# GpSimd splits the weights behind the first layernorm's operations, and two normalisations take two per-row scalars

**Trace summary.** How to read it: one execution, slowest core, us unless ns; L and a number is a source line. 1 busy time by engine, 2 the same in 40 slices (tenths; PEclk the granted TensorE clock), 3 DMA queues, 4 the chain that set the end, 5 groups by cost and what they waited for, 6 DMA issues and landing times.

```text
span 465.5 us, 12494 instructions
## 1 busy us (share of the span) xinstructions
PE 393.8 (85%) x4014; PEld 329.3 (71%) x4014; DVE 299.8 (64%) x808; ACT 222.8 (48%) x576; POOL 216.4 (46%) x252
## 2 busy tenths in 40 slices
PE   7888899888988899889997868999999999998300
PEld 5666667666776667667776757999988999887200
DVE  2636877778667877788764268666666566655166
ACT  2224356544664356544544274788445555544200
POOL 1135567565766567665554200777214444333300
PEclk9989999999999999999999997999999999999755
DMA  7910213151141420500000000223323333332396
GB/s 183 328 64 13 57 46 104 56 147 46 18 140 55 129 58 14 145 11 0 13 1 2 2 0 1 103 102 107 97 59 115 114 114 114 113 95 89 98 283 218
DMA packets 30583, 40.21 MB, mean 86 GB/s; under 512 B 6354, under 2 KB 23634, under 8 KB 30546
## 3 DMA queue, kind: packets, MB, share of 16 engines
q1 hardware_dynamic: 24210, 27.56, 20.9%
q0 software_dynamic: 3456, 9.46, 5.7%
q10 hardware_dynamic: 2880, 2.69, 1.8%
HBM read 22.88 MB, written 16.81 MB: 85 GB/s over the span
## 4 chain that ended last, share of the span: by engine, by line
PE 52%; DVE 18%; issue 12%; DMA 7%; ACT 2%; POOL 2%; DVEq 1%; POOLq 0%; SPq 0%; ACTq 0%
PE ps L761 22%; PE ps L524 5%; DVE smax L1252 4%; PE ps L640 4%; DMA y_rows<-e_y,out_row 4%; PE ps L627 3%; DMA yg<-y_rows 3%; PE ps L602 3%; PE ps L533 2%; PE ps L571 2%; PE ps L856 2%; DVE xn L1239 2%; PE ps L841 2%; DVE kv_bd L1202 1%; PE ps L515 1%
## 5 line engine op out<-in xcount | busy, mean ns | idle before, releaser
L495 POOL DMA_INDIRECT y_rows<-e_y,out_row x40 | 38.4, 959 | 69.6 <-ACT e_y L1110 32.7
L761 PE MATMUL ps<-w_hi,xh 128*128 (+1 forms) x144 | 49.8, 346 | 9.4 <-DVE xl L1363 5.8
L436 POOL TENSOR_TENSOR sc<-sc,smax 128x1024 f32<-128x1024 f32 x16 | 32.7, 2041 | 43.3 <-DVE smax L1252 43.3
L761 PE MATMUL ps<-w_hi,xl 128*128 (+1 forms) x144 | 47.3, 328 | 0.0
L761 PE MATMUL ps<-w_lo,xh 128*128 (+1 forms) x144 | 47.0, 327 | 0.0
L487 POOL DMA_INDIRECT xs_rows<-x_send,pos x32 | 30.9, 966 | 29.8 <-DVE pos L1462 20.4
L681 PE MATMUL ps<-zeros 128*128 128x256 f32 x142 | 40.2, 416 | 4.2 <-DVE key_off L1297 2.9
L429 POOL TENSOR_TENSOR bias_t<-alibi,key_off 128x1024 f32<-128x1024 f32 x16 | 37.8, 2364 | 0.0
L761 PEld LDWEIGHTS ps<-w_hi,xh 128*128 128x128 f32 x144 | 27.4, 190 | 13.6 <-issue 6.4
L402 POOL TENSOR_TENSOR st<-mv,eps 128x1 f32<-128x1 f32 x32 | 6.1, 190 | 59.9 <-DVE mv L1164 30.7
L681 PEld LDWEIGHTS ps<-zeros 128*128 128x128 f32 x142 | 26.4, 201 | 7.9 <-issue 3.1
(11 more groups left out here) (178 smaller groups left out, 1143.8 us busy)
## 6 DMA issues: line engine op xcount, KB each, us to landing
w_stage<-in_w_ffn_dram SPq DMA_DIRECT2D x12, 496.0 KB, 3.8
xs_rows<-zeros SPq DMA_DIRECT2D x5, 1028.0 KB, 7.3
xs<-xs_rows SPq DMA_DIRECT2D x40, 128.5 KB, 2.1
yg<-y_rows SPq DMA_DIRECT2D x16, 256.0 KB, 3.8
ctxT<-in_ctxT_dram SPq DMA_DIRECT2D x16, 128.0 KB, 2.1
out_dram<-y ACTq DMA_DIRECT2D x16, 128.0 KB, 3.8
x_all<-in_x_dram SPq DMA_DIRECT2D x1, 1664.0 KB, 9.8
y_rows<-e_y,out_row POOLq DMA_INDIRECT x40, 2.9
```

The lines of the kernel that those rows point to most:

```text
L436: nc.gpsimd.tensor_tensor(v, v, spread(smax[:, :].rearrange("p (h o) -> p h o", o=1), 2, S), ALU.subtract).then_inc(sm["sub_ready"], 1)
L495: nc.gpsimd.indirect_dma_start(out=y_d[:, :], out_offset=bass.IndirectOffsetOnAxis(ap=out_row[:, q:q + 1], axis=0), in_=e_y[:, q, :], in_o ...
L761: mm = T.matmul(out_ap, lhs, rhs[rows, cols], start=st, stop=en)
```

**Timings so far.**

| | us |
|---|---|
| runs | 467.52 median (465.21 to 468.42) |
| the profiled execution's own time | 467.31 |
| its span | 465.5 |
| PE busy | 393.8 (85%) |
| PE weight loads busy | 329.3 (71%) |
| DVE busy | 299.8 (64%) |
| ACT busy | 222.8 (48%) |
| POOL busy | 216.4 (46%) |

**Reference program.**

```
x = x + linear_attention(layernorm(x), wq, bq, wk, bk, wv, bv, wo, bo)   # 16 heads of 16
x = x + cross_attention(layernorm(x), ctx, mask, Wq, Wk, Wv, Wo)         # 16 query heads, 4 key heads, alibi, softmax
x = x + ffn(layernorm(x))                                                # 8 experts, the best 2 of each row, and a shared expert
layernorm(x) = (x - mean(x)) / sqrt(var(x) + 1e-5)                       # over the 256 columns of a row
```

**Modification.** On POOL, `rstd1(t + 2)` moves ahead of `split_low` in the body; nothing else moves. On DVE, `ln1_norm` and `ln2_norm` become a tensor_scalar instruction, with the mean and the factor both as per-row scalars and x as the only tensor input. The arithmetic is the same.

```
@@ body of POOL
                 if has(t, 0):
                     rstd2(t)
+                if has(t, 2):
+                    rstd1(t + 2)
                 if splits(t):
                     split_low(t - FIRST_SPLIT, q)
-                if has(t, 2):
-                    rstd1(t + 2)
@@ ln1_norm
-                V.scalar_tensor_tensor(out=xn1[:, :], in0=xt(t), scalar=mv1[:, 0:1], in1=spread(rs1[:, :], 1, D),
-                                       op0=ALU.subtract, op1=ALU.mult).then_inc(sm["ln1_done"], 1)
+                V.tensor_scalar(xn1[:, :], xt(t), mv1[:, 0:1], rs1[:, :], ALU.subtract, ALU.mult).then_inc(sm["ln1_done"], 1)
@@ ln2_norm
-                V.scalar_tensor_tensor(out=xn2[:, :], in0=xt(t), scalar=mv2[:, 0:1], in1=spread(rs2[:, :], 1, D),
-                                       op0=ALU.subtract, op1=ALU.mult).then_inc(sm["ln2_done"], 1)
+                V.tensor_scalar(xn2[:, :], xt(t), mv2[:, 0:1], rs2[:, :], ALU.subtract, ALU.mult).then_inc(sm["ln2_done"], 1)
```

**Predicted.** DVE's ln2_norm waiting for POOL's split was taken to hold up the chain, with PE next. 12 x 1.63 = 19.6 plus 0.6 gave 20.2 off 467.31, 447.1, then 447.3 for the median; range 442.5 to 456.

**After the run.** New time over old: 0.9484, so faster.

The changed kernel takes 442.38 us (median of 4 runs, 442.02 to 447.04) against 467.97 for the kernel before (4 runs, 465.21 to 469.15): a ratio of 0.9484, 95% interval 0.9408 to 0.9560. Run again unaltered twice, beside the kernel before each time, the same kernel came to 444.77 (ratio 0.9534, 0.9493 to 0.9574) and 445.43 (0.9523, 0.9493 to 0.9554), both inside the range, so its gain is nearer 4.7 to 4.8% than 5.2%. The profiled execution took 442.26 us.

A forecast was written before the change was run, and what follows sets the result against it.

The forecast's parts named there:

- The stall on DVE: ln2_norm in the twelve bodies with a split waits for POOL's split; the new order gains DVE 2.05 us a body.
- The new form at 0.34: Each normalisation as tensor_scalar on DVE takes 0.34 us instead of 0.48, with bounds of 0.2 and 0.48.
- PE sets the pace next: In bodies with a split, PE bounds after the change, 0.4 of DVE's gain lying beside it; chance 0.62.
- 1.63 a body: Gain in each of twelve split bodies: PE's idle time and regained overlap, 1.67, less a 0.04 wait; 19.6 us.
- the wait of L565 for o: PE reaches L565's weight load 1.66 after query_kv starts, divide's o comes at 1.69: a 0.04 wait.
- 0.6 in the bodies ahead of the stage: From the kernel's start to body 1, five normalisations on the chain gain 0.13 us each.
- B: Rival: another wait (divide before L565, kf behind the bias, subtract_max before the exponential) comes between; 451 to 461 us, chance 0.20.
- E: Rival: gain beyond PE's idle time, DVE's chain allowing 2.18 a body; 441 us, chance 0.07.
- C: Rival: the block moves to ln1_norm, which meets the split's end and waits for subtract_max; 466 to 467 us, chance 0.08.
- D: Rival: DVE gets no turn between back-to-back POOL instructions, L515 starts 3.0 later; about 503 us, chance 0.03.
- The argument that DVE got its turn at 226 us: Against D: at 226.29 kf began on DVE although the next POOL instruction stood right behind the bias.
- Moving the split cost nothing: The later split delays neither subtract_max nor PE; w_lo comes 2.4 later, covered; without that cover, 2.4 a tile.

The follow-up runs named there:

- e1: The kernel before with the changed order on POOL alone, both normalisations in the old form with two tensor inputs: 445.39 us, ratio 0.9572.
- e2: The kernel before with the new form of both normalisations alone, POOL keeping the old order: 463.60 us, ratio 0.9942.
- e3: The kernel before with the split as two back-to-back POOL instructions of 128x496: 466.74 us in one run.
- e5: The changed kernel with a second POOL instruction of the split's size, writing an unread tile, right ahead of each split: 466.85 us in one run.
- e8: e4 with ln1_norm in front of score_max on DVE, so that it asks in the middle of the split: 451.02 us in one run.
- e4: The changed kernel without the two warming products ahead of transpose_x2 in bodies 2 to 13: 440.39 us, ratio 0.9436; run again, 443.30 us.

**Why the prediction was right, and what was mis-sized.**

- **The stall on DVE is the rest of a POOL instruction, and the order removes it: right.** e1 and e2 separate it from the new form, e3, e5 and e8 show the hold moving with the POOL instruction's end. DVE's gain was put at 2.05 for `ln2_norm` and was 2.00 (2.32 to 0.32).
- **The new form at 0.34: too low, 0.40.** I added 0.06 for one per-row scalar; it has two, and 0.15 + 0.13 + 2 x 0.06 = 0.40. The half rate fits this one length, which doesn't prove it, and the error is covered by PE.
- **PE sets the pace next: right.** All of the stretch is PE, and e4 measures DVE's chain 0.26 behind; I had 0.4.
- **1.63 a body: too small, 1.79.** L580, L665 and L515 start at exactly the distances read ahead of the result: 0.97, 0.86 and 0.61. Three things make up the difference. From L665 to L558 the products run closer when PE comes without a wait, 1.28 instead of 1.34 (159.03 to 160.37, 144.66 to 145.94 now). So they do from L580 to L657, 0.22 instead of 0.27. And the wait of L565 for o, 0.04 in the sum, is not there: L565 starts 1.17 after L515 now and 1.16 before in the body of rows 8. Together that is 0.15 of the 0.16 a body; 12 x 0.16 = 1.9 us.
- **0.6 in the bodies ahead of the stage: too large.** A normalisation that isn't held got 0.07 shorter (0.48 to 0.41), not 0.13, which makes 0.35 for five. This trace has 0.45, but body 2 began at 49.2 to 50.2 in three traces of one kernel, so it can't be measured.
- **Bodies 14 on: no change forecast, 3.1 measured in this execution.** The repeats have `pos` to the end 2.4 and 0.2 below the kernel before, so most of this is what one execution differs from the next. It is the larger part of the difference between 447.3 and 442.4, 3.1 of 4.9. The steady-stage gain was 21.6, and before's 467.3 less 21.6 and 0.5 is 445.2, where the repeats lie.
- **Rivals B and E:** no wait came up between, as B had it; PE has no idle time ahead of L565, L627 or L548 in the steady stage. E's 441 lies close to the first set, but its 2.18 a body didn't come: 1.79 did.
- **Rivals C and D were right about the mechanism and wrong about the case.** `ln1_norm` does get held when it meets a POOL instruction (e8), and it can lose a seam between two of them (e5). The argument that DVE got its turn at 226 us held only because it had been waiting already. What kept C away was the wait of `subtract_max` for `score_max`, as the prediction argued, and the margin is small: `ln1_norm` starts 0.17 before it.
- **Moving the split cost nothing: right.** POOL's busy time is 217.2 against 216.4, and no SP refill shows up ahead of an ACT `split_high`.

**What to carry to other kernels.**

When a cheap DVE instruction has a bimodal duration, look at what POOL started just ahead of it: the longer value is its own time plus the rest of that POOL instruction. Put the long POOL instruction where DVE works on PSUM or reduces, and behind the short ones that DVE waits for; changing the DVE instruction's form need not free it. Before costing such a gain, read where PE would be if it waited for nothing, from start-to-start distances in stretches where it doesn't wait: that, and not the stall, is what comes back (here 1.79 a body for a stall of 2.0).

**What the runs showed of the hardware.**

- A normalisation, or `q_feature`, on DVE and an elementwise instruction on POOL exclude each other for an instruction at a time, both ways. POOL's last rows show it too: `subtract_max` takes 1.90 in e8, with no normalisation beside it, 2.00 behind the new form of `ln1_norm` and 2.07 behind the old. `score_add`, `block_diagonal` and `score_max`, which read PSUM or reduce, run beside the split and are not held (1.22, 0.41 and 1.21 with the split beside them and without).
- The held DVE instruction gets going before the POOL record ends: 0.19 before it in the kernel before (156.50 against 154.39 + 2.40 - 0.48), 0.25 in e2 and e8, and 0.13 for `q_feature` behind the second half in e3. This takes the instruction's own time to be what it is alone.
- At the seam between two POOL instructions, DVE that was already waiting got in in all twelve bodies of e3. In e5 a difference of 0.07 us in arrival decided over 2.1 us of waiting. By what order the two engines are served isn't shown beyond that.
- A tensor_scalar with one SBUF tensor and two 128x1 scalars, fp32 128x256, takes 0.40 alone and 2.27 under a split. "SBUF — State Buffer" of the Trainium skill, Who interferes with whom, says that tensor_scalar can take both ports and then contends; the trace agrees.
